# Issuing the stores of a DCT residual kernel from ScalarE's DMA queue

**Trace summary.** One profiled execution on the slowest core, in us unless ns is written; L12 is line 12 of the kernel. 1 busy time (PEld: TensorE's weight loads), 2 busy tenths in 40 slices (PEclk: granted clock), 3 DMA queues, 4 the chain that ended last, 5 costly groups with the idle time before them and its releaser, 6 DMA issues.

```text
span 1692.7 us, 51394 instructions
## 1 busy us (share of the span) xinstructions
PE 1668.3 (99%) x20740; PEld 1658.6 (98%) x20740; DVE 1400.2 (83%) x2514; ACT 1248.7 (74%) x2114; POOL 1174.2 (69%) x1029
## 2 busy tenths in 40 slices
PE   6999999999999999999999999999999999999998
PEld 6999999999999999999999999999999999999998
DVE  7988888888888888888888888888888888888874
ACT  4677777777777777777777777777777777777775
POOL 3677777777777777777777776776767777677775
PEclk8999999999999999999999999999999999999999
DMA  9999999999999999999999999999999999999997
GB/s 276 316 328 321 325 320 320 326 326 324 329 308 319 326 325 324 322 328 317 327 321 319 316 326 322 329 324 321 325 322 323 325 324 321 323 328 327 321 318 224
DMA packets 667067, 540.25 MB, mean 319 GB/s; under 512 B 8272, under 2 KB 536784, under 8 KB 666832
## 3 DMA queue, kind: packets, MB, share of 16 engines
q1 hardware_dynamic: 666832, 536.97, 106.3%
HBM read 268.50 MB, written 268.44 MB: 317 GB/s over the span
## 4 chain that ended last, share of the span: by engine, by line
PE 66%; DMA 23%; DVE 6%; SPq 2%; issue 2%; ACT 0%; POOL 0%; DVEq 0%; ACTq 0%; POOLq 0%
PE t_ps L421 38%; DMA x_ring<-x_dram 23%; PE y_ps L435 9%; PE y_ps L438 9%; PE y_ps L437 9%; DVE x_ring L320 3%; DVE part_stats L243 3%; SPq L192 1%; PE chain_ps L446 1%; SPq L184 0%; SPq L218 0%; ACT t_sb L369 0%; ACT th L369 0%; POOL tl L395 0%; DVE sum_of_means L254 0%
## 5 line engine op out<-in xcount | busy, mean ns | idle before, releaser
L395 POOL TENSOR_TENSOR tl<-t_sb,th 128x1024 f16<-128x1024 f32 x512 | 1093.5, 2136 | 508.6 <-ACT t_sb L369 471.6
L421 PE MATMUL t_ps<-dct,x_ring 128*128 128x128 f32 x8192 | 1035.7, 280 | 8.9 <-DMA x_ring<-x_dram 5.8
L369 ACT ACTIVATE th<-t_ps,inverse 128x512 f16<-128x512 f32 x1024 | 704.8, 688 | 403.1 <-PE t_ps L421 368.0
L421 PEld LDWEIGHTS t_ps<-dct,x_ring 128*128 128x128 f32 x8192 | 961.4, 193 | 9.3 <-issue 5.8
L320 DVE SCALAR_TENSOR_TENSOR x_ring<-y_ps,undo,x_ring 128x1024 f32<-128x1024 f32 x513 | 654.8, 1276 | 130.9 <-PE y_ps L438 129.7
L243 DVE BATCH_NORM_STATS2 part_stats<-x_ring 128x6 f32<-128x512 f32 x1024 | 653.8, 681 | 127.2 <-DMA x_ring<-x_dram 127.2
L435 PE MATMUL y_ps<-dh,th 128*128 128x128 f16 x4096 | 712.5, 219 | 1.4 <-POOL tl L395 1.4
L438 PE MATMUL y_ps<-dh,tl 128*128 128x128 f16 x4096 | 712.6, 219 | 0.0
L437 PE MATMUL y_ps<-dl,th 128*128 128x128 f16 x4096 | 712.5, 219 | 0.0
L369 ACT ACTIVATE t_sb<-t_ps,inverse 128x512 f32<-128x512 f32 x1024 | 706.2, 690 | 0.0
L437 PEld LDWEIGHTS y_ps<-dl,th 128*128 128x128 f16 x4096 | 400.8, 98 | 5.9
(11 more groups left out here) (20 smaller groups left out, 136.7 us busy)
## 6 DMA issues: line engine op xcount, KB each, us to landing
out_dram<-x_ring SPq DMA_DIRECT2D x255, 1024.0 KB, 9.4
x_ring<-x_dram SPq DMA_DIRECT2D x254, 0.5 KB, 9.7
x_ring<-x_dram SPq DMA_DIRECT2D x4, 512.0 KB, 6.4
out_dram<-x_ring SPq DMA_DIRECT2D x1, 512.0 KB, 5.7
out_dram<-x_ring SPq DMA_DIRECT2D x2, 256.0 KB, 4.9
dct<-dct_dram SPq DMA_DIRECT2D x1, 64.0 KB, 1.8
```

The costliest lines, as they stand in the source:

```text
L369: last = nc.scalar.activation(into, t, ACT.Identity, scale=inverse[:, b, 1, i:i + 1])
L395: nc.gpsimd.tensor_tensor(tl[:, g % SPLIT_RING, :], t_sb[:, g % T_RING, :], th[:, g % SPLIT_RING, :], ALU.subtract).then_inc(tl_done, 1)
L421: last = nc.tensor.matmul(t_ps[n % T_BANKS][:, i % (BANK // P) * P:(i % (BANK // P) + 1) * P], x_ring[:, s, i * P:(i + 1) * P], dct[:, :], ...
```

**Timings so far.**

| what | value |
|---|---|
| time, median of 3 runs | 1695.39 us (1694.2 to 1698.12) |
| the profiled execution | 1694.53 us, its span 1692.7 us |
| TensorE (PE) busy | 1668.3 us, 99% |
| VectorE (DVE) busy | 1400.2 us, 83% |
| ScalarE (ACT) busy | 1248.7 us, 74% |
| GpSimd (POOL) busy | 1174.2 us, 69% |
| moved | 540.25 MB, mean 319 GB/s |
| TensorE's granted clock | 0.995 of full speed |

**Task.**

```python
# x: (16, 256, 128, 128) float32
def _L0_conv_ref(x):
    Wx = dct_filter(W); Wy = dct_filter(H)
    y = jnp.einsum('bchw,vw->bchv', x, Wx)
    return jnp.einsum('bchv,kh->bckv', y, Wy)

def _gn(v, G=32, eps=1e-5):          # 8 channels are one group
    g = v.reshape(B_, G, C_ // G, H_, W_)
    m = mean(g); s = var(g)
    return ((g - m) / jnp.sqrt(s + eps)).reshape(v.shape)

return x + _L0_conv_ref(_gn(x))
```

**Patch.** ScalarE issues every store, 1 MiB per pair, ahead of its copies of a group, four groups after the pair's second group; the last ones follow its last copy. The sync queue issues loads alone, each waiting only for the store of its slot's old content, so up to 32 groups ahead instead of 28.

```diff
-LOAD_AHEAD = 28
+STORE_LAG = 4
 ...
         def _(sp):
-            def store(g):
-                s = slot(g) // PAIR
-                sp.wait_ge(added, g + 1)
-                sp.dma_start(
-                    pairs_out[g // PAIR],
-                    x_ring[:, s * PAIR:(s + 1) * PAIR, :].rearrange("p g (i w) -> p (g i) w", w=P),
-                ).then_inc(stored[s], 16)
 ...
-            def step(g):
-                if g % PAIR == PAIR - 1:
-                    if inside(g) and g != groups - 1:
-                        store(g)
-                    ahead = g + LOAD_AHEAD + 1 - PAIR
-                    if inside(ahead):
-                        load(ahead)
 ...
-            for g in range(SINGLE_LOADS - LOAD_AHEAD, groups):
-                step(g)
-            store_part(groups - 2, 0, IMAGES)
-            store_part(groups - 1, 0, IMAGES // 2)
-            store_part(groups - 1, IMAGES // 2, IMAGES // 2)
+            for g in range(SINGLE_LOADS, groups, PAIR):
+                load(g)
 ...
         def _(act):
+            def store(g):
+                s = slot(g) // PAIR
+                act.wait_ge(added, g + 1)
+                act.dma_start(
+                    pairs_out[g // PAIR],
+                    x_ring[:, s * PAIR:(s + 1) * PAIR, :].rearrange("p g (i w) -> p (g i) w", w=P),
+                ).then_inc(stored[s], 16)
 ...
             for g in range(groups):
+                if inside(g - STORE_LAG) and (g - STORE_LAG) % PAIR == PAIR - 1:
+                    store(g - STORE_LAG)
                 if g in FIRST_ROOTS:
                     take_root(FIRST_ROOTS.index(g))
 ...
                 copy_t(g)
+            store(groups - PAIR - 1)
+            store_part(groups - 2, 0, IMAGES)
+            store_part(groups - 1, 0, IMAGES // 2)
+            store_part(groups - 1, IMAGES // 2, IMAGES // 2)
```

More of the change, by code:

```diff
@@ L371, in copy_t, with store_part @@
                     last.then_inc(t_copied, 1)
+            def store(g):
[5 more added lines that the diff above has]
+                ).then_inc(stored[s], 16)
+            def store_part(g, first, images):
+                s, i = slot(g) // PAIR, g % PAIR * IMAGES + first
+                if first + images < IMAGES:
+                    act.wait_ge(last_half, 1)
+                else:
+                    act.wait_ge(added, g + 1)
+                act.dma_start(
+                    pairs_out[g // PAIR][:, i:i + images, :],
+                    x_ring[:, slot(g), first * P:(first + images) * P].rearrange("p (i w) -> p i w", w=P),
+                ).then_inc(stored[s], 16)
             def take_root(m):
```

**Estimate beforehand.** TensorE was taken to set the pace, busy 798.98 of 800 us, with transfers close behind. Nothing was won or lost in the steady stretch and 8 us lost at the start: 1695.4 + 8 = 1703 us, 8 in 10 between 1690 and 1775.

**After the run.** About level: a run takes 0.2% less time than it did.

| | before | with the change |
|---|---|---|
| time, median of 12 runs each | 1697.02 us (1694.2 to 1701.73) | 1693.3 us (1692.2 to 1695.83) |
| the profiled execution | 1694.53 us, span 1692.7 us | 1692.6 us, span 1690.8 us |

The ratio is 0.998, 95% interval 0.9971 to 0.9988: faster by 0.2%, where 1703 us, slower, was forecast. In the profiled executions the difference is 1.9 us; the medians differ by 3.7, and only the profiled ones can be taken apart. On the chip of the last three experiments the change came out slower.

The account below looks back on a forecast made before the run.

Parts of the forecast that it names:

- Moving the stores touches neither much, so there is hardly anything to win.: TensorE's 24.4 us idle lies mostly in the first 50 us (14.4) and last 43 (8.1); moving stores hardly changes either.
- That an issue's length is mostly waiting for room, and 0.4 us would fit.: Steady stretch, between ScalarE's copies: a pair leaves about 1.5 us, so a 0.4 us store issue fits and TensorE notices nothing.
- The 0.37 us taken for an idle queue: Sync queue before the change: a store issued into an idle queue takes 0.37 us, where stores otherwise take 2.81 us.
- Four starting stores of 3.5 us, 8 us lost.: Start, 14 pair loads back to back: four stores held some 3.5 us each, 2 us past the slack, 8 us lost.
- The other side at 1695 us.: Whole kernel, strongest way to not slower: queues don't hold each other up, starting stores take 0.4 us; within 0.2%, chance 0.37.

Follow-up runs that it names:

- the last three experiments: Kernel before, unchanged, traced: 1690.26 us; the change, unchanged: 1693.25 us; the change with each load held to 24 groups ahead: 1689.63 us.

**Why the prediction of a slower kernel was wrong.**

The main cause of the measured 0.2%: before the change, the single queue brought loads ever later, as the trace of that comparison shows. From about group 280 of 512 on, VectorE had to wait for nearly every load (115.3 us in the second half), its sums for the normalization came late to TensorE, and a group took 3.2568 us instead of 3.2358. That is 4.2 us between groups 300 and 500 alone, in the profiled execution, and start times put all of it at the two small matmuls per eight groups that add up the statistics. With stores on a queue of their own, a load lands some 26 us before it is needed, and nothing of this is left. The change pays about 3.3 us for it at the start. The two traced executions differ by 1.9 us, the medians by 3.7; what the untraced executions of the kernel before lost beyond that isn't shown.

Point by point:

- *"Moving the stores touches neither much, so there is hardly anything to win."* This step failed. It read TensorE's 798.98 busy us of 800, and full clock, as a stretch with nothing to win, and put late loads at nothing, though it had seen transfers close behind and a sync queue almost always inside an issue. In the second half, 850 to 1650 us, TensorE was busy 798.78 of 800 us too, and still lost over 4 us. Busy time hides that: a matmul of the second transform is shown as 0.22 us long, with an end that is modelled, while the next starts 0.056 us after it, so small gaps are covered. The profile did show the loss elsewhere. VectorE waited 129 times and 127.2 us in all for loads, 115.3 us of it after 900 us. Here a wait that grew along the run meant a supply that fell behind.
- *That an issue's length is mostly waiting for room, and 0.4 us would fit.* This was right for the steady stretch. The median store issue fell from 2.88 to 0.38 us, and a copy of ScalarE starts 0.57 us after the one before, whether a store is issued between them or not. The 0.37 us taken for an idle queue, at 1664.40 us, was of a queue with one store still under way until 1666.14 us; with none, at 1670.75 us, a store took 0.37 us too.
- *Four starting stores of 3.5 us, 8 us lost.* That held stores stop ScalarE and then TensorE at the start was right, the size was not. The first four stores took 0.4 us each; the holding began with the fifth. Ten stores took over 1 us, four of them 3 to 5 us, and groups 14 to 28 took 3.28 us longer. With the loads held back to 24 groups, which shortened this jam, these groups took no longer than before and the kernel took 1689.63 us instead of 1693.25 on the same chip.
- *The other side at 1695 us.* It assumed that the kernel before lost nothing, so it stopped short of the 1693.3 us measured beside 1697.0.

The sign hangs on how well the one queue keeps up, and that wasn't the same each time; whether it goes with the chip or with the occasion, no run separates. Later, on two chips, the kernel before, unchanged, took 1690.3 and 1690.1 us. On the second of them a trace of it shows why: its loads stayed 5 us early or more, and its groups took 3.2358 us to the end. There the change took 1693.25 us, ratio 1.0022 (1.0014 to 1.0031), slower by what it lost before group 28 and nothing else. Two queues with loads held to 28 groups ahead kept loads some 25 us early, nearly as the change does, and held to 24 ahead they stayed 9.5 us early or more, while on one queue with loads 32 ahead they were 12.1 us early at group 100 and 0.1 at group 510. So the queue, not the depth, is what helps. Loads 26 ahead in one queue took 1695.8 us where 28 ahead took 1690.3, which shows that the price of late loads is real.

Why the single queue fell 0.65% short of TensorE in the first comparison (3.2568 to 3.2358 us) and kept up in the last isn't settled: no run tells. Nor does one tell why one queue fell behind with loads 26 and 32 ahead on the chip on which, with 28 ahead, the kernel took 1690.3 us. Loads held to 24 groups ahead weren't tried beside the first comparison; 1693.3 - 3.3 = 1690 us is an estimate for it, from the loss at the start there.

**What to carry to other kernels.**

Where supply and use run within a per cent of each other, an engine that is busy 99.9% proves nothing: follow the margin from landing to use along the run, and look whether a wait on loads grows. The same kernel took 1697.0 us in one comparison and 1690.3 in the next, 0.4% apart, so a gain of 0.2% belongs to the comparison that it was measured in until it is seen on a second chip. When a queue is moved to a computing engine, its steady cost may be nothing and its start the whole price, as here: hold back what runs ahead until the first transfers of the other queue have found room.

**What the runs showed of the hardware.**

Two queues carried more than one when both had work waiting. From 55 to 105 us, the kernel before and then the change (stretch, length, busy us and count of TensorE's matmuls and weight loads, VectorE, ScalarE and GpSimd, granted clock, DMA share, GB/s):

```profile
55.00:105.00 50.00, 48.98 (x615) 48.62 (x613) 46.14 (x84) 36.61 (x63) 34.56 (x32) 1.00 1.08 326
```

```profile
55.00:105.00 50.00, 46.49 (x571) 45.58 (x570) 43.12 (x80) 33.54 (x59) 31.69 (x27) 1.00 1.09 363
```

That is 363 GB/s against 326, with the 16 engines fully taken up in both (shares of 1.09 and 1.08), and 360 against 327 in traces of the same two kernels from another chip or occasion. TensorE uses 2 MiB in 2 x 3.2358 us, 324 GB/s, so one queue was just at its limit and two were not. That more of what landed were loads, 11 beside 7 stores against 7 beside 8, doesn't explain it: loads alone on the one queue, from 15 to 45 us, came to 292 GB/s. In every run with two queues one had the loads and the other the stores; whether it is the second queue as such, or loads and stores no longer taking turns, no run separates. The Trainium skill, "DMA: Bandwidth & Descriptors", section "Rules for kernel authors", says that spreading transfers over several issuing engines doesn't help bandwidth and only saves the time to issue. This case's traces differ, 363 against 326 GB/s, and the measurement decides.

A store's issue held ScalarE for over 2 us only while two earlier stores were under way. With the change, 244 of 255 pair stores were issued with at most one under way and took 0.38 us in the median, 1.67 at most; the five issues over 2 us, up to 4.96, each began with two under way and ended between 0.3 us before and 0.8 us after the older of them landed. The 4.96 us fell in a stretch, 78 to 103 us, in which no load took over 1 us to issue, so a long issue of the sync queue wasn't what held it. The Trainium skill, "Perfetto Trace Analysis", section "DMA Instruction — HWDGE", says that the profile's span of such an instruction covers taking the descriptor generator and using it, and not the data's way. The trace agrees: stores whose median issue is 0.38 us land 9.8 us after it in the median.
